# Cross-attention in a decoder layer: the second half of the output projection moved into the next batch, the row maxima issued one block earlier

### Which function is being tuned?

```python
# q: x after the first layer norm; k = v: the context; 16 heads of 32
qh = (q @ Wq + bq).reshape(B, LQ, HEADS, D_K).transpose(0, 2, 1, 3)
kh = (k @ Wk + bk).reshape(B, LKV, HEADS, D_K).transpose(0, 2, 1, 3)
vh = (v @ Wv + bv).reshape(B, LKV, HEADS, D_K).transpose(0, 2, 1, 3)
scores = jnp.einsum('bhqd,bhkd->bhqk', qh, kh) * scale
attn = jax.nn.softmax(scores, axis=-1)
out = jnp.einsum('bhqk,bhkd->bhqd', attn, vh)
concat = out.transpose(0, 2, 1, 3).reshape(B, LQ, D_MODEL)
x = _layernorm(q + concat @ Wo + bo)
```

### Which lines change?

The second half of a batch's output projection is no longer done at its end but between the first four and the next four heads' scores of the following batch; the last batch's stands alone at the end. The residual and the layer norm of that half move with it on VectorE and GpSimd. The scores for the maxima of heads 8 to 15 each move one block ahead, so that heads 8 and 9 follow 6 and 7 and the last two stand before the last block of the query projection. The transposes of the maxima stand between that block and the first half of the output projection; they write bank 2 in place of bank 0 and no longer wait for the low parts of the queries. Three engines' loops are unrolled for the first two batches, too (`steps` in place of `batch_pairs`).

```diff
--- before.py
+++ after.py
@@ -1430,22 +1430,19 @@
                                              pt[:, h % SLOTS, c * L:(c + 1) * L], start=c == 0, stop=c == NC - 1)
                 last.then_inc(pv_mm.sem, 1)
 
-            def transpose_max(b, newest):
+            def transpose_max(b):
                 after(pe, maxes, b)
-                after(pe, q_los, newest)
                 for c in range(NC):
-                    last = pe.transpose(bank[0][0:H2, c * P:(c + 1) * P], mx[:, c, :], ident[:, :])
+                    last = pe.transpose(bank[2][0:H2, c * P:(c + 1) * P], mx[:, c, :], ident[:, :])
                 last.then_inc(mt_mm.sem, 1)
 
-            def project_out(b, c, newest, ahead=0):
+            def project_out(b, c, newest):
                 after(pe, o_los, b)
                 after(pe, k_los, newest)
                 after(pe, outs, b)
                 for k in range(KT):
                     last = three_pass(pe, bank[4 + c][:, :], (o_hi[:, k, c * P:(c + 1) * P], o_lo[:, k, c * P:(c + 1) * P]),
                                       (w_o[0][:, k, :], w_o[1][:, k, :]), k == 0, k == KT - 1)
-                    if ahead and k == KT - 3:
-                        transpose_max(plus(b, 1), newest)
                 last.then_inc(wo_mm.sem, 1)
 
             pe.wait_ge(small_in, 16 * SMALL)
@@ -1475,14 +1472,16 @@
             last.then_inc(bv_mm, 1)
             for h in range(2, H2):
                 scores_for_max((0, 0), 0, h)
-            transpose_max((0, 0), (0, 1))
+            transpose_max((0, 0))
             pe.wait_ge(w_los, 5)
             pe.wait_ge(bo_set, 1)
 
-            def step(b, par, ahead):
+            def step(b, par, ahead, behind):
                 nb, np_, mb_ = plus(b, 1), 1 - par, plus(b, 2)
                 for h in range(GH):
                     scores(b, par, h, ahead)
+                if behind:
+                    project_out(plus(b, -1), 1, plus(b, 1) if ahead else b)
                 for g in range(1, GROUPS):
                     for j in range(GH):
                         scores(b, par, g * GH + j, ahead)
@@ -1505,15 +1504,19 @@
                     if ahead > 1:
                         project_values(mb_, c)
                     maxes_of(4 + 2 * c)
+                maxes_of(8)
                 for g in range(GROUPS):
                     if ahead > 1:
                         project_queries(mb_, g)
-                    maxes_of(8 + 2 * g)
-                newest = plus(b, ahead)
-                project_out(b, 0, newest, ahead)
-                project_out(b, 1, newest)
-
-            batch_pairs(pe, step)
+                    if g < GROUPS - 1:
+                        maxes_of(10 + 2 * g)
+                if ahead:
+                    transpose_max(nb)
+                project_out(b, 0, plus(b, ahead))
+
+            steps(pe, step)
+            last_b = (B // 2 - 1, 1)
+            project_out(last_b, 1, last_b)
 
         @block.scalar
         def _(act):
@@ -1550,7 +1553,7 @@
                 after(act, mt_mm, b)
                 if not first:
                     landed(act, max_in, plus(b, -1), (b[1] - 1) % 2, 2)
-                act.activation(m_hi[:, :], bank[0][0:H2, 0:L], ACT.Copy, scale=-1.0).then_inc(m_his.sem, 1)
+                act.activation(m_hi[:, :], bank[2][0:H2, 0:L], ACT.Copy, scale=-1.0).then_inc(m_his.sem, 1)
 
             def exponent(b, h):
                 after(act, st_mm, b, h + 1)
@@ -1650,7 +1653,7 @@
                 after(dve, m_his, b)
                 if not first:
                     landed(dve, max_in, plus(b, -1), (b[1] - 1) % 2, 2)
-                dve.scalar_tensor_tensor(m_lo[:, :], bank[0][0:H2, 0:L], -1.0, m_hi[:, :].bitcast(F32), ALU.mult, ALU.subtract)\
+                dve.scalar_tensor_tensor(m_lo[:, :], bank[2][0:H2, 0:L], -1.0, m_hi[:, :].bitcast(F32), ALU.mult, ALU.subtract)\
                    .then_inc(m_los.sem, 1)
 
             def normalize(b, g):
@@ -1703,9 +1706,14 @@
             dve.tensor_tensor(bo[:, :], bank[6][:, :], bo[:, :], ALU.add).then_inc(bo_set, 1)
             max_low((0, 0), True)
 
-            def step(b, par, ahead):
-                nb, np_, mb_ = plus(b, 1), 1 - par, plus(b, 2)
-                for g in range(GROUPS):
+            def step(b, par, ahead, behind):
+                nb, np_, mb_, pb = plus(b, 1), 1 - par, plus(b, 2), plus(b, -1)
+                if behind:
+                    residual(pb, np_, 1)
+                normalize(b, 0)
+                if behind:
+                    normed(pb, np_, 1)
+                for g in range(1, GROUPS):
                     normalize(b, g)
 
                 def some(hs):
@@ -1727,11 +1735,11 @@
                 if ahead:
                     max_low(nb)
                 residual(b, par, 0)
-                residual(b, par, 1)
                 normed(b, par, 0)
-                normed(b, par, 1)
-
-            batch_pairs(dve, step)
+
+            steps(dve, step)
+            residual((B // 2 - 1, 1), 1, 1)
+            normed((B // 2 - 1, 1), 1, 1)
 
         @block.gpsimd
         def _(pool):
@@ -1777,7 +1785,9 @@
             pool.wait_ge(bo_set, 1)
             add_bias((0, 0), 0)
 
-            def step(b, par, ahead):
+            def step(b, par, ahead, behind):
+                if behind:
+                    row_scales(plus(b, -1), 1)
                 if ahead > 1:
                     context_low(plus(b, 2), par)
                 for g in range(GROUPS):
@@ -1785,9 +1795,9 @@
                 if ahead:
                     add_bias(plus(b, 1), 1 - par)
                 row_scales(b, 0)
-                row_scales(b, 1)
-
-            batch_pairs(pool, step)
+
+            steps(pool, step)
+            row_scales((B // 2 - 1, 1), 1)
 
 
 def ffn_layer(nc, io):
```

### Where does the old version spend its time?

The page is one execution under the profiler, slowest core; times in us unless marked ns, Lnnn a source line. Parts: engine busy times, 40 slices in busy tenths (PEclk is TensorE's granted clock), DMA queues, the critical chain, the costliest instruction groups (busy, mean ns, idle before and its releaser), DMA issues. The chain is left out here.

```text
span 1927.5 us, 40124 instructions
## 1 busy us (share of the span) xinstructions
PE 1788.4 (93%) x14248; PEld 1489.0 (77%) x14248; DVE 1158.9 (60%) x2059; ACT 698.8 (36%) x1450; POOL 468.6 (24%) x552
## 2 busy tenths in 40 slices
PE   3999999999999997689999999999869999999998
PEld 2778888888888875567787777777558989889896
DVE  5576777777777764367777777777644233333323
ACT  6444445544444431434434434443331111111111
POOL 3234444444444331212312222221200000000000
PEclk8899999999999997889999999999879999999999
DMA  4111121111111110735455444544160110101010
GB/s 137 23 32 46 50 57 41 41 42 42 41 41 55 43 43 12 215 84 139 110 126 125 122 122 123 128 114 116 46 215 23 43 44 22 44 22 44 22 44 22
DMA packets 165801, 137.68 MB, mean 71 GB/s; under 512 B 65136, under 2 KB 135792, under 8 KB 165744
## 3 DMA queue, kind: packets, MB, share of 16 engines
q1 hardware_dynamic: 165744, 136.93, 25.8%
HBM read 57.70 MB, written 28.31 MB: 45 GB/s over the span
## 5 line engine op out<-in xcount | busy, mean ns | idle before, releaser
L92 PE MATMUL f_bank<-f_xt_hi,f_w 128*128 128x256 f32 x1024 | 292.3, 285 | 1.8 <-DVE f_xt_lo L2003 1.8
L94 PE MATMUL f_bank<-f_xt_hi,f_w 128*128 128x256 f32 x1024 | 290.2, 283 | 0.0
L93 PE MATMUL f_bank<-f_xt_lo,f_w 128*128 128x256 f32 x1024 | 288.6, 282 | 0.0
L2013 DVE TENSOR_SCALAR f_hq<-f_bank,f_b 128x256 fp8e4<-128x256 f32 x128 | 61.8, 483 | 253.0 <-ACT f_hq L1969 252.3
L1969 ACT ACTIVATE f_hq<-f_bank,f_b 128x256 fp8e4<-128x256 f32 x128 | 60.5, 473 | 402.6 <-PE f_bank L94 402.6
L92 PEld LDWEIGHTS f_bank<-f_xt_hi,f_w 128*128 128x128 f32 x1024 | 193.9, 189 | 3.9 <-issue 2.1
L93 PEld LDWEIGHTS f_bank<-f_xt_lo,f_w 128*128 128x128 f32 x1024 | 194.6, 190 | 0.4
L94 PEld LDWEIGHTS f_bank<-f_xt_hi,f_w 128*128 128x128 f32 x1024 | 192.6, 188 | 0.0
L1645 DVE TENSOR_REDUCE c_mx<-c_bank 128x2 f32<-128x512 f32 x256 | 164.9, 686 | 36.8 <-PE c_bank L1395 36.8
L1560 ACT ACTIVATE c_pt<-c_bank 128x512 f32<-128x512 f32 x256 | 132.2, 615 | 89.6 <-PE c_bank L1412 89.6
L1660 DVE RECIPROCAL c_rec<-c_bank 128x256 f32<-128x256 f32 x64 | 112.5, 1758 | 53.9 <-PE c_bank L1428 52.3
(11 more groups left out here) (225 smaller groups left out, 4514.7 us busy)
## 6 DMA issues: line engine op xcount, KB each, us to landing
c_kst<-c_k_hi SPq DMA_DIRECT2D x128, 128.0 KB, 2.3
c_qst<-c_q_hi SPq DMA_DIRECT2D x128, 128.0 KB, 3.4
d_xt<-in_xt SPq DMA_DIRECT2D x16, 518.0 KB, 4.5
d_xn<-in_x SPq DMA_DIRECT2D x16, 512.0 KB, 3.6
x_scratch<-d_xn SPq DMA_DIRECT2D x16, 512.0 KB, 2.8
c_xr<-x_scratch SPq DMA_DIRECT2D x16, 512.0 KB, 4.7
c_kst<-c_k_lo SPq DMA_DIRECT2D x64, 128.0 KB, 2.3
c_qst<-c_q_lo SPq DMA_DIRECT2D x64, 128.0 KB, 3.2
```

Source lines behind the costliest of these rows:

```text
L92: pe.matmul(out, lhi, rhi, start=first, stop=False)
L93: pe.matmul(out, lhi, rlo, start=False, stop=False)
L94: return pe.matmul(out, llo, rhi, start=False, stop=last)
L2013: dve.tensor_scalar(hq[:, par, m, :], bank[j % 4][:, L:2 * L], b1[:, m:m + 1], 0.0, ALU.add, ALU.max, saturate=False)\
```

### How fast was the old version?

| what | value |
|---|---|
| time, median of 3 runs (range) | 1927.88 us (1926.77 to 1928.43) |
| the profiled execution: its time; its span | 1929.35 us; 1927.5 us |
| busy over the span: PE, DVE, ACT, POOL | 93%, 60%, 36%, 24% |
| granted TensorE clock, 870 to 1345 us (cross-attention) | 1.00 of full speed |
| scores for the maxima (L1395), 512 matmuls | 97.6 us busy, first at 814.4 us, last at 1373.8 us |
| reductions of the maxima (L1645), 256 | 164.9 us busy, 686 ns each |
| from the residual of the first half of a projection (1051.53 us) to that of the second (1054.31 us) | 2.78 us |

### Faster or slower?

Run time went up by 2.9%.

The kernel became slower: 1983.1 us (median; 1982.12 to 1988.11) against 1927.33 us, a ratio of 1.0294 with a 95% interval of 1.0276 to 1.0312. That lies above the range of the prediction (1944 to 1969). The profiled execution took 1982.12 us, with a span of 1980.3 us.

A forecast was written before the change was run, and what follows sets the result against it. TensorE was taken to bound the cross-attention. Added waits of 3.9 us less 1.35 removed gave +2.5 us a batch, +35 us over 14 batches, a little off for overlap: 1959 us, range 1944 to 1969.

The forecast's parts named there:

- Two waits are removed, 1.35 us a batch: First scores' wait for exponentials (about 0.75 us) and the transpose's wait in the first projection half (0.6 us) go: 1.35 us gained.
- VectorE's arrears cost 0.8 and 1.1 us: Scores for the maxima wait for VectorE's reductions: about 0.8 us at heads 8 and 9, about 1.1 us at 14 and 15.
- four heads in arrears: At the scores of heads 8 and 9, VectorE, at 0.64 us per head's maxima, was said to be four heads behind.
- The maxima land 2.0 us too late: Before the next scores: negated maxima land 5.0 us after the last query matmul, TensorE's work covers 3.0, so 2.0 us lost.
- The terms listed for the chain: After the last query matmul: high parts 0.84, low parts 0.87, low maxima 0.41, second DMA 0.6 later, landing 2.1; given as 5.0 us.
- +2.5 us a batch: Net per batch in the cross-attention: 3.9 us of added waits less 1.35 us of removed waits.
- +35 us, a little off for overlap: Whole kernel: +2.5 us over the 14 batches that project queries, slightly reduced because some waits may overlap.
- The strongest way to the other side: VectorE keeps up one block ahead and maxima leave about 2 us sooner: 14 times 1.2 us gained, 1911 us; faster 0.05.

### Why was the prediction wrong: the direction and the waits were right, TensorE's clock was left out?

**The main cause.** With the second half of the output projection moved, only 3.0 us of TensorE's work stand between the last query projection and the next scores, while the row maxima need 5.0 us to be split and to land. TensorE idles 2.03 us in every batch, and behind 12 of 14 such waits its granted clock fell to half (1.2 GHz in place of 2.4) for 3.4 us, which cost another 1.53 us each. With eight useless matmuls in that wait the clock held and the kernel took 1968.8 us, 14 us less than the changed one. With the half moved alone, the kernel took 1965.0 us against 1928.9: 36 of the 56 us (there the wait was longer, 2.5 us, and the drops fewer). The rest comes from the maxima one block ahead: with the second half put back at the end of its batch, the kernel took 1949.4 us, 34 less than with the whole change and 20 more than before.

**"Two waits are removed, 1.35 us a batch."** Right, a little small. From matmul start to matmul start the first scores lose 0.86 us less and the transposes 0.79 less: 1.65.

**"VectorE's arrears cost 0.8 and 1.1 us."** Right in size: 2.08 us together at the scores for the maxima (2.62 us with these scores one block ahead, 0.54 before). But VectorE was not "four heads in arrears": the four reductions in a row, 0.64 us each from 1038.18, had all but done two when TensorE ended heads 6 and 7 at 1040.02, and only those of 6 and 7 were still open; the kernel gives these scores two PSUM banks, one per head, so TensorE cannot be further ahead.

**"The maxima land 2.0 us too late."** Right: 2.03 us. The terms listed for the chain (0.84, 0.87, 0.41, 0.6 and 2.1) make 4.8 us and not 5.0; from the start of the high parts (1068.10) to the scores (1073.16) it measured 5.06. Making ScalarE and VectorE do the maxima ahead of the last query parts cut this wait to 1.1 us and the time to 1953.2 us, so it was their order, and not the DMA alone, that set it.

**"+2.5 us a batch."** Right for waits alone. The one full batch of the changed kernel (one that also projects for a later batch) in which the clock held took 39.20 us against 36.63, +2.57, and so did every full batch once useless matmuls filled the wait (1968.8 us in all).

**"+35 us, a little off for overlap", 1959 us.** This is the step that failed: the sum has no term for TensorE's clock. It priced a wait at its own length and took the work behind it at the speed of before, when the clock stood at 1.00 through the whole stretch. Twelve drops at 1.53 us are 18.4 us that no term holds; and taking some off for overlap was wrong too, as the waits lay one behind another in one engine's order. From the first scores of the first batch to those of the last the profiles differ by 52.4 us: 18.4 of clock and 34.0 that are left for the waits. The trace of before held a warning: its clock stood at 1.00 from 870 to 1345 us, where TensorE's matmuls waited at most 0.6 us at a time, but near the end of the cross-attention, behind a wait of 2.78 us for VectorE's reductions, it fell to half. The matmuls behind that wait, then the stretch after it (length; busy time of PE, PEld, DVE, ACT and POOL; granted clock 0.50; DMA):

```profile
1363.39 1.39 PE L1395 MATMUL c_bank<-c_kst,c_qst 96*128 96x256 f32 x4 [2.78 <-DVE c_mx L1645]
...
1363.40:1377.00 13.60, 12.48 (x37) 9.16 (x37) 9.57 (x15) 0.00 (x0) 3.04 (x3) 0.50 0.01 1
```

The Trainium skill, page "TensorE: Matmul & The Clock Gate", section "HAM oscillation — how this bites in real kernels", tells of a kernel whose TensorE waits for a DMA in each turn of its loop, loses its clock in that wait and begins the next turn at the lower speed, turn after turn. This trace agrees in that the drop came back with nearly every turn (12 of 14); filling the wait ended it. It differs in when: here the wait was 2.03 us, and the matmuls behind it still ran at full speed for 0.4 to 1.8 us; in one batch they went from 0.23 us apart to 0.43 at 1074.9, 1.8 us after the wait had ended at 1073.16.

**The strongest way to the other side** (VectorE keeps up, the maxima leave 2 us earlier, 1911 us) did not come about. Maxima done about 1 us earlier, with VectorE's arrears left as they were, still made 1953.2 us.

What stays open is what sets the moment of the fall. In the changed kernel batches began 40.74 us apart and the drops 40.96, so that the first fall came 0.67 us after its wait and each next one 0.22 us later, up to 1.78; then one batch kept its clock after a wait of 1.99 us, and behind the next wait the fall came at 0.36 us. With the second half moved alone, at waits of 2.4 to 2.6 us, it fell behind only 6 of 13. And in the kernel before it fell once, at 824 us, where TensorE's matmuls had waited 0.55 us at most in the 10 us before. So the length of one wait does not settle it; these rows suggest that its moment counts, too, but no run varied that alone.

### What carries over to other kernels?

Before work is moved off the end of a step, ask what it was hiding: a short transfer that the next step needs (here 5.0 us from the last query projection, 2.1 of it the landing) wants as much work of the same engine behind its issue as it takes to land. Price a new idle stretch on TensorE at its length and, beside that, at half clock for the matmuls behind it (here 2.0 and 1.5 us), and look for the granted clock in short stretches where the engine waits, as a slice of 49.5 us hid a drop of 3.4. And where an engine reduces what TensorE makes, moving TensorE's part ahead gains nothing while that engine is still in arrears.

### What did the hardware show that was not expected?

A wait of 2.0 us in a batch of 40 us was enough for the clock to fall, 12 times in 14, on an engine that is busy over nine tenths of its time; waits of 1.06 us at the same place (1.4 at the longest), with the maxima done earlier, left it at 1.00 throughout, and so did waits of at most 0.22 us, where useless matmuls filled the rest. The fall came with the matmuls already running again, 0.4 to 1.8 us after the wait. And useless matmuls in a wait made the kernel 14 us faster than the same kernel without them (1968.8 against 1983.1 us).
